# Fetching the next block's metadata and gate rows ahead of the wait for the added rows, in an attention and mixture-of-experts kernel on one core

## The chip, the core and the metric

The kernel runs on one NeuronCore of a Trainium2 chip. The metric is the device time in microseconds of one execution.

## What is computed

`x` has 8 sequences of 512 tokens with 256 features. An attention part (without softmax, with a group norm) and a feed-forward part are each wrapped in a layer norm that is shifted and scaled per sequence, and each is multiplied by a gate per sequence and feature before it is added to `x`. The feed-forward part routes every token to 2 of 8 experts. Cut to what matters here:

```python
x = x + ga * attn(layernorm(x) * (1 + ca) + sa)
h = layernorm(x) * (1 + cb) + sb
logits = h @ gate_w.T
weights, selected = phi_routing(logits)            # the two best of 8 experts
wte = zeros(T, E).at[arange(T)[:, None], selected].add(weights)
for e in range(E):
    u = silu(h @ w1[e].T) * (h @ w3[e].T)          # 256 -> 1024
    y = y + wte[:, e:e + 1] * (u @ w2[e].T)        # 1024 -> 256
x = x + gb * y
```

## The kernel before

The first part of the program (some 250 us) does attention, the second layer norm and the routing. It writes `x` after attention to `out`, and scatters each token's normed row into the regions of its two experts in a DRAM buffer `xg`. A row of `xg` holds 256 features and ten words of metadata: the token's weights for the 8 experts, its row in `out`, and its sequence (the row of the gate table `gbscr`).

The second part runs the experts. Each expert's rows are padded and taken in blocks of 256 rows; where an odd number of 128 is left, the last block of the expert is a *tail block* of 128 rows. In this input there are 35 blocks, 32 full and 3 tails. Loops run over pairs of experts and over an expert's blocks; the engines run the same loops on their own and meet at semaphores that count blocks (`g` is a block's number over all experts). For each block:

- SP loads the 256 features of its rows (`rows`), one block ahead.
- TensorE transposes them (L557), multiplies them by the expert's two up matrices (L574, eight tiles `f`; L612 in a tail block) and multiplies the result by the down matrix (L587; L628 in a tail block). Every product is made of three matmuls, of a high and a low part of each operand. The down product of tile `f` comes three tiles behind the up product. It starts only when VectorE has scaled the block ahead (`y_r`, L583).
- ScalarE makes `sg` (silu) and the high part `hhi`; VectorE makes `hf`, the product of the two up results (L1093), and the low part `hlo` (L1085), which TensorE's down product needs. In an expert's first block ScalarE and VectorE also split the next expert's weights (`whi`, `wlo`).
- VectorE scales the block's result (`gated`, L1108, two instructions, one in a tail block): result times the rows' expert weight (from `meta`) times the rows' gate (`gbr`), into `ysb`. It waits for the gate rows (`gb_ld`) and for TensorE (`y_ps`), and signals `y_r`. Then it goes on to the next block's `hf`: VectorE takes its instructions in order.
- GpSimd (L1223 to L1240) loads the block's metadata (`meta`, L1228), waits for it, loads the gate rows by the sequence numbers in it (`gbr`, two indirect DMAs, L1232), waits for `y_r`, adds the scaled rows to `out` by the row numbers in `meta` (two indirect DMAs that accumulate, L1237), and waits for these to land (`add_st`). The wait is needed before the next adds, as a token's row is added to by two experts. `meta`, `gbr` and `ysb` exist once each.

`hold` is a wait for a semaphore, followed by an increment of a counter that keeps the wait where it is written. All of GpSimd's DMAs go through one queue.

Of the kernel before, what the change touches and what calls it, by code (L numbers as in the profile page):

```python
# [11 lines left out]
I32 = mybir.dt.int32  # L12
# [4 lines left out]
P = 128  # L17
B, S, D = 8, 512, 256
E, F = 8, 1024
# [3 lines left out]
BLK = 256  # L23
NT = BLK // P
# [6 lines left out]
CAP = B * S + BLK  # L31
META = D
TOK, BAT = D + E, D + E + 1
RW = D + E + 2
# [52 lines left out]
def has(b):  # L87

    return not isinstance(b, int) or 0 <= b < B
# [22 lines left out]
def adaln_moe_kernel(nc, x, modc_in, modb_in, attp, cst, we, out):  # L112
    _, CW = constants()
    ctx = ExitStack()
    with ctx:
        def sb(name, shape, dt=F32, stack=ctx):
            return stack.enter_context(nc.sbuf_tensor(name, shape, dt))

        def sem(name):
            return ctx.enter_context(nc.semaphore(name))  # L120
# [3 lines left out]
        gbscr = nc.dram_tensor("gbscr", [B, D], F32, kind="Internal").ap()  # L124
        xg = nc.dram_tensor("xg", [E * CAP, RW], F32, kind="Internal").ap()
# [14 lines left out]
        def c(name):  # L140
            a, n = CW[name]
            return C[:, a:a + n]
# [73 lines left out]
        wlo[1] = sb("wlo1", [P, NCH * WC], F32R)  # L216
        rows = sb("rows", [P, NT, D])
        meta = sb("meta", [P, NT, RW - D])
        xhi = sb("xhi", [P, KH, BLK], F32R)
        xlo = sb("xlo", [P, KH, BLK], F32R)  # L220
        sg = sb("sg", [P, 2, BLK])
# [3 lines left out]
        gbr = sb("gbr", [P, NT, D])  # L225
        ysb = sb("ysb", [P, NT, D])
# [22 lines left out]
        tb_l, tab_r, pad_r, pad_st = (sem(n) for n in ("tb_l", "tab_r", "pad_r", "pad_st"))  # L249
        row_ld, tp_ps, xh_r, xT_r, gu_ps, sg_r, hf_r, hi_r, hs_r = (  # L250
            sem(n) for n in ("row_ld", "tp_ps", "xh_r", "xT_r", "gu_ps", "sg_r", "hf_r", "hi_r", "hs_r"))
        y_ps, y_r, gb_ld, add_st, mt_ld = (sem(n) for n in ("y_ps", "y_r", "gb_ld", "add_st", "mt_ld"))

        def part(tile, table, name):
            at = 0
# [18 lines left out]
        def routed_rows(b, q):  # L274

            return h2_last if isinstance(b, int) and b == B - 1 else h2[q]
# [10 lines left out]
        def hold(eng, s, value):  # L287


            if not (isinstance(value, int) and value <= 0):  # L290
                eng.wait_ge(s, value)
                eng.sem_inc(held, 1)

        def linker(eng, s, b, per, wait_ge=lambda eng, s, v: eng.wait_ge(s, v)):

            n = [0]

            def link(ins):
                n[0] += 1
                assert n[0] <= per  # L300
                ins.then_inc(s, 1)
                wait_ge(eng, s, b * per + n[0])
            return link
# [5 lines left out]
        def slots(b, q):  # L309
            return slot_last if isinstance(b, int) and b == B - 1 else slot[q]  # L310
# [7 lines left out]
        def residual(eng, i, q):  # L318

            hold(eng, mb_ld, i * 16 + 16)  # L320
            eng.tensor_tensor(split(xb(i), a=NJ), split(xb(i), a=NJ),  # L321
                              modb[q][:, 1:2, :].broadcast_to([P, NJ, D]), ALU.add).then_inc(gaob, 1)
# [819 lines left out]
        @block.gpsimd  # L1142
        def _(pool):

            pool.memset(spare[:, 0:1], 0.0).then_inc(hf_r, 4)
            pool.memset(spare[:, 1:2], 0.0).then_inc(y_r, 1)
            pool.memset(spare[:, 2:3], 0.0).then_inc(y_ps, 1)
            pool.memset(spare[:, 3:4], 0.0).then_inc(tp_ps, 1)


            pool.dma_start(base[:, :], cst[:, CW["region"][0]:CW["region"][0] + E]).then_inc(scat, 16)

            def rstd(b, mv, nm, ve, rs, ready, l, done, normed):

                hold(pool, ready, b + 1)
                hold(pool, done, b)
                hold(pool, normed, b)
                pool.tensor_scalar(ve[:, :], mv[:, :, 1], EPS, None, ALU.add).then_inc(l, 1)
                hold(pool, l, b * 2 + 1)
                pool.tensor_tensor(rs[:, :], ve[:, :], c("half"), ALU.pow).then_inc(l, 1)  # L1160
                hold(pool, l, b * 2 + 2)
                pool.tensor_tensor(nm[:, 1, :], nm[:, 0, :], rs[:, :], ALU.mult).then_inc(done, 1)

            def group_norm(i):
                link = linker(pool, gn_l, i, 6, hold)
                hold(pool, g_cp, i + 1)
                link(pool.tensor_tensor(gnt[:, 0, :], gst[:, 0, :], gst[:, 0, :], ALU.mult))
                link(pool.tensor_tensor(gnt[:, 1, :], gst[:, 1, :], gnt[:, 0, :], ALU.subtract))
                link(pool.tensor_scalar(gnt[:, 2, :], gnt[:, 1, :], EPS, None, ALU.add))
                link(pool.tensor_tensor(gnt[:, 3, :], gnt[:, 2, :], c("half")[:, 0:KH], ALU.pow))  # L1170
                link(pool.tensor_tensor(gns[:, 0, :], gnt[:, 3, :], gnw, ALU.mult))
                link(pool.tensor_tensor(gnt[:, 4, :], gst[:, 0, :], gns[:, 0, :], ALU.mult))
                pool.tensor_tensor(gns[:, 1, :], gnb, gnt[:, 4, :], ALU.subtract).then_inc(gn_r, 1)

            def scatter(b, q, lo=0, hi=2 * NJ):

                hold(pool, sl_r, b + 1)
                for n in range(lo, hi):
                    pool.indirect_dma_start(xg, bass.IndirectOffsetOnAxis(ap=slots(b, q)[:, n:n + 1], axis=0),  # L1179
                                            routed_rows(b, q)[:, n % NJ, :], None)\  # L1180
                        .then_inc(scat_end[b - (B - 2)] if isinstance(b, int) and b >= B - 2 else scat, 16)

            def second_rstd(b):
                rstd(b, mv2, nm2, ve2, rs2, bn2, r2l, r2, xn2_r)

            def step(i, q):
                cur, nxt, prv, old, nx2 = has(i), has(i + 1), has(i - 1), has(i - 2), has(i + 2)
                if prv and nxt:
                    second_rstd(i - 1)
                if cur:  # L1190
                    group_norm(i)

                    hold(pool, mb_ld, i * 16 + 16)
                    pool.tensor_tensor(owg[:, :, :], ow, modb[q][:, 0:1, :].broadcast_to([P, KH, D]), ALU.mult)\
                        .then_inc(owg_r, 1)
                if cur and nxt:
                    residual(pool, i, q)
                if nx2:
                    rstd(i + 2, mv1, nm1, ve1, rs1, bn1, r1l, r1, xn_r)
                if isinstance(i, int) and i == B - 1:  # L1200

                    second_rstd(i - 1)
                    pool.wait_ge(scat, 16 + (i - 2) * 128)
                    scatter(i - 2, q, 0, SPLIT)
                    second_rstd(i)
                    scatter(i - 2, q, SPLIT)
                elif old:
                    scatter(i - 2, q)

            pool.wait_ge(c_ld, 16)  # L1210
            rstd(0, mv1, nm1, ve1, rs1, bn1, r1l, r1, xn_r)
            pool.wait_ge(a_ld, 16)
            steps(pool, step, -1, B + 1, 2, B - 3)

            pool.wait_ge(tab_r, 1)
            pool.wait_ge(x1_st, 16 * B)


            pool.wait_ge(scat, 16 + 128 * (B - 2))
            for s in scat_end:  # L1220
                pool.wait_ge(s, 128)

            def expert(e, half, more, full, tail, g0):  # L1223
                hold(pool, pad_st, e * 16 + 16)
                with pool.Fori(0, full + tail) as k:
                    g = g0 + k

                    pool.dma_start(meta[:, :, :], xg[bass.ds(e * CAP + k * BLK, BLK), D:RW].rearrange("(t p) d -> p t d", t=NT))\  # L1228
                        .then_inc(mt_ld, 16)
                    hold(pool, mt_ld, g * 16 + 16)  # L1230
                    for t in range(NT):
                        pool.indirect_dma_start(gbr[:, t, :], None, gbscr,  # L1232
                                                bass.IndirectOffsetOnAxis(ap=meta[:, t, E + 1:E + 2].bitcast(I32), axis=0))\
                            .then_inc(gb_ld, 16)
                    hold(pool, y_r, g + 2)
                    for t in range(NT):
                        pool.indirect_dma_start(out, bass.IndirectOffsetOnAxis(ap=meta[:, t, E:E + 1].bitcast(I32), axis=0),  # L1237
                                                ysb[:, t, :], None, bounds_check=B * S - 1, oob_is_err=False,
                                                compute_op=ALU.add).then_inc(add_st, 16)
                    hold(pool, add_st, g * 32 + 32)  # L1240

            experts(pool, tab, expert)


# [44 lines left out]
```

## Time and profile before

| | |
|---|---|
| median of 3 timed runs | 888.08 us (887.35 to 890.53) |
| span of the profiled execution | 887.3 us |
| TensorE busy (matmuls) | 794.6 us |
| VectorE, ScalarE, GpSimd busy | 489.3, 364.4, 358.4 us |

The page of the profile gives the profiled execution's own time as its span, from the first to the last instruction; no other time is known of that execution. Matmuls overlap and their ends are modelled, so TensorE's busy time tells that it works and not how well. An engine's waits are listed with what ended them; a wait costs time only if the engine that sets the pace is held by it in the end.

### The profile page before, as it was taken

What the parts mean: (1) busy time and instruction counts of PE and PEld (TensorE: products, weight loads), DVE (VectorE), ACT (ScalarE), POOL (GpSimd) and SP (SyncE); (2) the same over time, 40 slices, a digit from 0 to 9 for tenths busy, and PEclk for the clock granted to TensorE, in tenths of its full rate; (3) what the DMA queues carried; (4) which work ended last, traced back from release to release, by engine and by line L of the source; (5) the groups of instructions that cost most, each with busy time, mean ns of one, the idle gap of its engine ahead of it and who ended that gap; (6) DMA issues with size and microseconds to landing.
All of it is one profiled execution on the core that took longest, in us unless ns stands there. A gap on an engine that the chain in (4) does not pass through costs nothing.

```text
span 887.3 us, 17914 instructions
## 1 busy us (share of the span) xinstructions
PE 794.6 (90%) x5848; PEld 733.5 (83%) x5849; DVE 489.3 (55%) x1332; ACT 364.4 (41%) x790; POOL 358.4 (40%) x368
## 2 busy tenths in 40 slices
PE   6988988855589999998999999899999999998994
PEld 4766666633389999988999999799989999988993
DVE  5577888786664464436346544554464465443442
ACT  3345554415344363425345333433454354432341
POOL 1254777766723332433343334233333332433332
PEclk9999999986699999999999999999999999999997
DMA  8501222232762253225324422442262222221221
GB/s 346 192 1 49 98 97 96 96 121 91 238 201 48 49 158 80 47 62 137 80 54 110 107 60 54 106 107 62 46 177 48 49 46 47 42 55 38 36 48 22
DMA packets 42877, 79.87 MB, mean 90 GB/s; under 512 B 6752, under 2 KB 26776, under 8 KB 42592
## 3 DMA queue, kind: packets, MB, share of 16 engines
q0 software_dynamic: 17664, 26.66, 15.5%
q1 hardware_dynamic: 18272, 34.00, 11.7%
q10 hardware_dynamic: 6912, 18.88, 7.1%
q8 instruction: 12, 0.20, 0.1%
q14 instruction: 17, 0.14, 0.1%
HBM read 55.99 MB, written 24.31 MB: 90 GB/s over the span
## 4 chain that ended last, share of the span: by engine, by line
PE 42%; DMA 21%; issue 15%; POOL 9%; DVE 6%; ACT 3%; POOLq 2%; DVEq 0%; SPq 0%; ACTq 0%
PE ps L574 22%; PE ps L587 11%; DMA out<-ysb,meta 8%; DMA gbr<-gbscr,meta 7%; DMA meta<-xg 5%; PE ps L508 2%; POOL xg L1179 2%; POOL X L321 2%; PE ps L546 1%; DVE ysb L1108 1%; POOL out L1237 1%; PE ps L474 1%; ACT xn L662 1%; PE ps L557 1%; POOL rs L1160 1%
## 5 line engine op out<-in xcount | busy, mean ns | idle before, releaser
L574 PE MATMUL ps<-xhi,whi 128*128 128x256 f32 x1024 | 214.4, 291 | 7.9 <-issue 7.9
L574 PE MATMUL ps<-xhi,wlo 128*128 128x256 f32 x1024 | 209.2, 286 | 0.0
L574 PE MATMUL ps<-xlo,whi 128*128 128x256 f32 x1024 | 208.9, 286 | 0.0
L781 ACT ACTIVATE sg<-ps 128x256 f32<-128x256 f32 x256 | 97.5, 381 | 222.7 <-PE ps L574 215.9
L1237 POOL DMA_INDIRECT out<-ysb,meta x70 | 116.6, 1665 | 176.5 <-DVE ysb L1108 161.9
L1093 DVE TENSOR_TENSOR hf<-ps,sg 128x256 f32<-128x256 f32 x256 | 108.1, 422 | 120.5 <-ACT sg L781 111.3
L574 PEld LDWEIGHTS ps<-xhi,whi 128*128 128x128 f32 x1024 | 162.0, 195 | 9.9 <-issue 9.5
L1085 DVE TENSOR_TENSOR hlo<-hf,hhi 128x256 fp32r<-128x256 f32 x256 | 108.7, 425 | 100.2 <-ACT hhi L768 99.3
L574 PEld LDWEIGHTS ps<-xhi,wlo 128*128 128x128 f32 x1024 | 162.1, 194 | 0.0
L574 PEld LDWEIGHTS ps<-xlo,whi 128*128 128x128 f32 x1024 | 161.6, 193 | 0.0
L768 ACT ACTIVATE hhi<-hf 128x256 fp32r<-128x256 f32 x256 | 106.7, 417 | 131.3 <-DVE hf L1093 130.1
L587 PE MATMUL ps<-whi,hhi 128*128 128x256 f32 x512 | 146.0, 285 | 13.8 <-DVE hlo L1085 13.8
L587 PE MATMUL ps<-wlo,hhi 128*128 128x256 f32 x512 | 145.0, 283 | 0.0
L587 PE MATMUL ps<-whi,hlo 128*128 128x256 f32 x512 | 145.0, 283 | 0.0
L1232 POOL DMA_INDIRECT gbr<-gbscr,meta x70 | 70.2, 1003 | 101.6 <-DMA meta<-xg 88.1
L587 PEld LDWEIGHTS ps<-whi,hhi 128*128 128x128 f32 x512 | 98.4, 192 | 15.4 <-DVE hlo L1085 15.4
L587 PEld LDWEIGHTS ps<-whi,hlo 128*128 128x128 f32 x512 | 98.2, 192 | 0.0
L587 PEld LDWEIGHTS ps<-wlo,hhi 128*128 128x128 f32 x512 | 98.1, 192 | 0.0
L1228 POOL DMA_DIRECT2D meta<-xg x35 | 27.9, 797 | 142.5 <-issue 142.5
L1108 DVE SCALAR_TENSOR_TENSOR ysb<-ps,meta,gbr 128x256 f32<-128x256 f32 x67 | 29.5, 480 | 79.9 <-DMA gbr<-gbscr,meta 74.2
L1179 POOL DMA_INDIRECT xg<-h,slot x56 | 56.7, 1012 | 29.1 <-issue 14.9
L971 DVE TENSOR_TENSOR wlo<-raw,whi 128x768 fp32r<-128x768 f32 x64 | 60.8, 955 | 7.4 <-ACT whi L676 7.3
(181 smaller groups left out, 944.2 us busy)
## 6 DMA issues: line engine op xcount, KB each, us to landing
raw<-we ACTq DMA_DIRECT2D x48, 384.0 KB, 3.8
rows<-xg SPq DMA_DIRECT2D x36, 256.0 KB
raw<-we SPq DMA_DIRECT2D x16, 384.0 KB, 5.1
modb<-modscr SPq DMA_DIRECT2D x8, 512.0 KB, 4.4
out<-X SPq DMA_DIRECT2D x8, 512.0 KB, 4.9
X<-x SPq DMA_DIRECT2D x1, 2560.0 KB, 18.3
xg<-padt SPq DMA_DIRECT2D x8, 266.0 KB, 3.2
X<-x SPq DMA_DIRECT2D x3, 512.0 KB, 11.7
```

Source lines behind the costliest of these rows:

```text
L574: mm = pe.matmul(ps[f % 4][:, o:o + BLK], a[:, at:at + P], b_[:, k, :], start=(k == 0 and a is hi and b_ is xhi), stop=(k == KH - 1 and b_ ...
L587: mm = pe.matmul(ps[4 + t][:, 0:D], a[:, f, t * P:(t + 1) * P], b_[:, at:at + D], start=(f == 0 and a is hhi and b_ is hi), stop=(f == NF ...
L768: act.activation(hhi[:, f, :], hf[:, f, :], ACT.Copy).then_inc(hi_r, 1)
L781: act.activation(sg[:, f % 2, :], ps[f % 4][:, 0:BLK], ACT.Silu).then_inc(sg_r, 1)
L971: return dve.tensor_tensor(wlo[dst][:, bass.ds(chunk * WC, WC)], raw[:, bass.ds(chunk * WC, WC)], whi[dst][:, bass.ds(chunk * WC, WC)].bit ...
L1085: dve.tensor_tensor(hlo[:, f, :], hf[:, f, :], hhi[:, f, :].bitcast(F32), ALU.subtract)\
L1093: dve.tensor_tensor(hf[:, f, :], ps[f % 4][:, BLK:2 * BLK], sg[:, f % 2, :], ALU.mult)\
L1108: ins = dve.scalar_tensor_tensor(ysb[:, t, :], ps[4 + t][:, 0:D], meta[:, t, bass.ds(e, 1)], gbr[:, t, :], ALU.mult, ALU.mult)
L1179: pool.indirect_dma_start(xg, bass.IndirectOffsetOnAxis(ap=slots(b, q)[:, n:n + 1], axis=0), routed_rows(b, q)[:, n % NJ, :], None)\
L1228: pool.dma_start(meta[:, :, :], xg[bass.ds(e * CAP + k * BLK, BLK), D:RW].rearrange("(t p) d -> p t d", t=NT))\
L1232: pool.indirect_dma_start(gbr[:, t, :], None, gbscr, bass.IndirectOffsetOnAxis(ap=meta[:, t, E + 1:E + 2].bitcast(I32), axis=0))\
L1237: pool.indirect_dma_start(out, bass.IndirectOffsetOnAxis(ap=meta[:, t, E:E + 1].bitcast(I32), axis=0), ysb[:, t, :], None, bounds_check=B ...
```

## The change

GpSimd's loop is turned by one step. Ahead of the first expert it loads the metadata and the gate rows of block 0. Then, for each block g (`finish`), once VectorE has scaled it: copy the row numbers out of `meta` into a new small tile `rowid` and wait for the copy; issue the load of the next block's metadata into `meta`; issue the two adds of block g, with `rowid` as index; wait for the metadata; issue the two loads of the next block's gate rows; and only then wait for the adds of block g to land. The next block is the same expert's next one, or the first block of the next expert (`pad_st` is then awaited ahead of it). The last block has no next, and only copies and adds.

```diff
+        rowid = sb("rowid", [P, NT], I32)
...
+            def weights_of(first):
+
+                pool.dma_start(meta[:, :, :], xg[bass.ds(first, BLK), D:RW].rearrange("(t p) d -> p t d", t=NT))\
+                    .then_inc(mt_ld, 16)
+
+            def gates(g):
+
+                hold(pool, mt_ld, g * 16 + 16)
+                for t in range(NT):
+                    pool.indirect_dma_start(gbr[:, t, :], None, gbscr,
+                                            bass.IndirectOffsetOnAxis(ap=meta[:, t, E + 1:E + 2].bitcast(I32), axis=0))\
+                        .then_inc(gb_ld, 16)
+
+            def finish(g, following):
+
+
+                hold(pool, y_r, g + 2)
+                pool.tensor_copy(rowid[:, :], meta[:, :, E:E + 1].bitcast(I32).rearrange("p t o -> p (t o)")).then_inc(id_r, 1)
+                hold(pool, id_r, g + 1)
+                if following is not None:
+                    weights_of(following)
+                for t in range(NT):
+                    pool.indirect_dma_start(out, bass.IndirectOffsetOnAxis(ap=rowid[:, t:t + 1], axis=0),
+                                            ysb[:, t, :], None, bounds_check=B * S - 1, oob_is_err=False,
+                                            compute_op=ALU.add).then_inc(add_st, 16)
+                if following is not None:
+                    gates(g + 1)
+                hold(pool, add_st, g * 32 + 32)
+
+            pool.wait_ge(pad_st, 16)
+            weights_of(0)
+            gates(0)
+
             def expert(e, half, more, full, tail, g0):
-                hold(pool, pad_st, e * 16 + 16)
-                with pool.Fori(0, full + tail) as k:
-                    g = g0 + k
-
-                    pool.dma_start(meta[:, :, :], xg[bass.ds(e * CAP + k * BLK, BLK), D:RW].rearrange("(t p) d -> p t d", t=NT))\
-                        .then_inc(mt_ld, 16)
-                    hold(pool, mt_ld, g * 16 + 16)
-                    for t in range(NT):
-                        pool.indirect_dma_start(gbr[:, t, :], None, gbscr,
-                                                bass.IndirectOffsetOnAxis(ap=meta[:, t, E + 1:E + 2].bitcast(I32), axis=0))\
-                            .then_inc(gb_ld, 16)
-                    hold(pool, y_r, g + 2)
-                    for t in range(NT):
-                        pool.indirect_dma_start(out, bass.IndirectOffsetOnAxis(ap=meta[:, t, E:E + 1].bitcast(I32), axis=0),
-                                                ysb[:, t, :], None, bounds_check=B * S - 1, oob_is_err=False,
-                                                compute_op=ALU.add).then_inc(add_st, 16)
-                    hold(pool, add_st, g * 32 + 32)
+                n = full + tail
+                with pool.If(n > 1):
+                    with pool.Fori(1, n) as k:
+                        finish(g0 + (k - 1), e * CAP + k * BLK)
+                if more:
+                    hold(pool, pad_st, e * 16 + 32)
+                    finish(g0 + (n - 1), (e + 1) * CAP)
+                else:
+                    finish(g0 + (n - 1), None)
```

What stands in GpSimd's program is shown at two places. The first is the loop over the blocks of the last expert. Before (a DMA row is written destination, source and index tile; L291 and L1225 are the counting of `hold` and of the loop):

```order
203 L1228 DMA meta<-xg 128x2x10
204 L291 ISA
205 L1232 DMA gbr<-gbscr,meta 128x256 [waits mt_ld]
206 L1232 DMA gbr<-gbscr,meta 128x256
207 L291 REGISTER_ALU
208 L1237 DMA out<-ysb,meta 4096x256 [waits y_r]
209 L1237 DMA out<-ysb,meta 4096x256
210 L291 ISA
211 L1225 ISA [waits add_st]
```

And in the changed kernel, the same loop (its lines are numbered anew, and L292 is `hold`'s count):

```order
248 L1241 COPY rowid<-meta 128x2 [waits y_r]
249 L292 REGISTER_ALU
250 L1226 ISA [waits id_r]
251 L1226 DMA meta<-xg 128x2x10
252 L1246 DMA out<-ysb,rowid 4096x256 x2
253 L292 ISA
254 L1233 DMA gbr<-gbscr,meta 128x256 [waits mt_ld]
255 L1233 DMA gbr<-gbscr,meta 128x256
256 L292 ISA
257 L1260 REGISTER_ALU [waits add_st]
```

The metadata and gate loads, which stood behind the wait for `add_st` of the block ahead and before the wait for `y_r`, now stand between the wait for `y_r` and the wait for `add_st`, the metadata ahead of the adds and the gate rows behind them.

The second place is the end of the program on GpSimd, the last block, which in the kernel before is the last turn of the loop shown above. In the changed kernel it has code of its own:

```order
261 L1241 COPY rowid<-meta 128x2 [waits y_r]
262 L292 REGISTER_ALU
263 L1246 DMA out<-ysb,rowid 4096x256 [waits id_r]
264 L1246 DMA out<-ysb,rowid 4096x256
265 L292 ISA
266 L115 UNCONDITIONAL_BRANCH [waits add_st]
```

Between `y_r` and the last two adds there is now the copy and the wait for it (`id_r`).

## Rows read from the trace of the kernel before

**Rows 1.** The page: its head, and the chain that ended last by engine.

```profile
span 887.3 us, 17914 instructions
PE 794.6 (90%) x5848; PEld 733.5 (83%) x5849; DVE 489.3 (55%) x1332; ACT 364.4 (41%) x790; POOL 358.4 (40%) x368
...
PE 42%; DMA 21%; issue 15%; POOL 9%; DVE 6%; ACT 3%; POOLq 2%; DVEq 0%; SPq 0%; ACTq 0%
```

**Rows 2.** Waits, whole span: total us, times, longest us.

```profile
POOL gbr L1232 <- DMA meta<-xg: 88.1, 34, 5.2
DVE ysb L1108 <- DMA gbr<-gbscr,meta: 74.2, 23, 8.1
...
PE ps L587 <- DVE hlo L1085: 13.8, 8, 2.9
```

**Rows 3.** Timeline of GpSimd, 388 to 406: start, duration, [idle before].

```profile
388.43 1.62 POOL L1237 DMA_INDIRECT out<-ysb,meta  x1 [4.01 <-DVE ysb L1108]
390.35 1.57 POOL L1237 DMA_INDIRECT out<-ysb,meta  x1 [0.30 <-issue]
396.16 0.80 POOL L1228 DMA_DIRECT2D meta<-xg  x1 [4.24 <-issue]
399.20 1.00 POOL L1232 DMA_INDIRECT gbr<-gbscr,meta  x1 [2.25 <-DMA meta<-xg]
400.51 0.95 POOL L1232 DMA_INDIRECT gbr<-gbscr,meta  x1 [0.30 <-issue]
405.48 1.63 POOL L1237 DMA_INDIRECT out<-ysb,meta  x1 [4.02 <-DVE ysb L1108]
```

**Rows 4.** Timeline of VectorE: scaling of the first tail block.

```profile
404.09 0.48 DVE L1108 SCALAR_TENSOR_TENSOR ysb<-ps,meta,gbr 128x256 f32<-128x256 f32 x1 [8.05 <-DMA gbr<-gbscr,meta]
```

**Rows 5.** Busy time by stretch: two undisturbed ones, then those with waits.

```profile
core 0: us, PE busy (x) PEld busy (x) DVE busy (x) ACT busy (x) POOL busy (x), PEclk, DMA share, GB/s
315.74:328.73 12.99, 12.99 (x109) 12.99 (x110) 10.43 (x21) 9.17 (x20) 4.27 (x3) 1.00 0.62 156
833.95:851.62 17.67, 17.67 (x150) 17.65 (x149) 8.28 (x20) 6.91 (x17) 5.95 (x6) 1.00 0.25 45
398.93:435.60 36.67, 32.80 (x257) 32.39 (x257) 19.74 (x41) 16.85 (x38) 12.19 (x10) 0.95 0.46 117
489.27:508.43 19.16, 17.98 (x150) 17.72 (x149) 9.55 (x22) 7.71 (x19) 5.87 (x5) 1.00 0.46 113
560.95:615.92 54.97, 50.78 (x405) 50.17 (x405) 27.64 (x60) 23.34 (x55) 17.84 (x15) 0.97 0.39 93
651.89:673.34 21.45, 19.43 (x151) 19.21 (x149) 9.65 (x22) 7.81 (x19) 7.24 (x6) 0.92 0.42 103
799.09:816.26 17.17, 14.66 (x111) 14.46 (x109) 5.40 (x14) 4.86 (x13) 6.08 (x6) 0.90 0.10 18
```

**Rows 6.** Timeline of TensorE: the expert's first matmul and first down product.

```profile
398.93 0.38 PE L574 MATMUL ps<-xhi,whi 128*128 128x256 f32 x1 [1.14 <-issue]
...
407.82 0.39 PE L587 MATMUL ps<-whi,hhi 128*128 128x256 f32 x1 [2.88 <-DVE hlo L1085]
```

**Rows 7.** Issue to landing, by tile: of the gate rows, then of the adds.

```profile
DMA to landing us min/median/max: 3.0/3.6/4.6
DMA to landing us min/median/max: 2.7/3.9/6.0
```

**Rows 8.** Small operations of GpSimd: busy us, mean ns | idle before.

```profile
L1158 POOL TENSOR_SCALAR ve<-mv 128x4 f32<-128x4 f32 x16 | 8.6, 539 | 26.0 <-DVE nm L845 25.9
...
L1171 POOL TENSOR_TENSOR gns<-gnt,A 128x2 f32<-128x2 f32 x8 | 1.6, 195 | 1.4 <-POOL gnt L1170 1.4
```

More of the change, by code:

```diff
@@ L251, in adaln_moe_kernel @@
             sem(n) for n in ("row_ld", "tp_ps", "xh_r", "xT_r", "gu_ps", "sg_r", "hf_r", "hi_r", "hs_r"))
-        y_ps, y_r, gb_ld, add_st, mt_ld = (sem(n) for n in ("y_ps", "y_r", "gb_ld", "add_st", "mt_ld"))
+        y_ps, y_r, gb_ld, add_st, mt_ld, id_r = (sem(n) for n in ("y_ps", "y_r", "gb_ld", "add_st", "mt_ld", "id_r"))
         def part(tile, table, name):
```

## The prediction

> **What bounds the kernel now.** I read the page first. TensorE is busy for 90% of a span of 887.3 us, yet the chain that ended last spends only 42% of the span on it, and a third on DMA landings and GpSimd [rows 1]. So there are stretches in which something other than matmuls sets the pace, although TensorE rarely looks idle. The list of waits says what it is: VectorE waited 23 times, 74.2 us in total, for the gate rows (`gbr`) before it could scale a block. TensorE itself waited only 8 times, 13.8 us in total, for `hlo`, the product that VectorE makes of the next block's first tile [rows 2]. Most of VectorE's waiting is therefore hidden, and the 74.2 us are not the prize.
>
> The timeline of GpSimd shows why the gate rows are late [rows 3]. One turn of its loop is a chain without overlap: add rows issued at 388.43 and 390.35, their landing awaited, metadata issued at 396.16, its landing awaited, gate rows issued at 399.20 and 400.51, and the next adds at 405.48. That is 17.05 us from first add to first add. VectorE's scaling of the tail block begins at 404.09, after 8.05 us of waiting for those gate rows [rows 4]. An undisturbed full block costs TensorE 17.67 us (the stretch 833.95:851.62, from the transposes of one block's rows to those of the next, with TensorE busy throughout at full clock) [rows 5]. So GpSimd keeps up by 0.6 us per full block, but a tail block is much shorter on TensorE than GpSimd's 17 us, and GpSimd then drags its delay along for several blocks.
>
> What that costs TensorE I read from the five stretches in which its eight waits lie, each from the first L574 of a block, or a block's L557 transposes, to a later block's transposes [rows 5]. The references are 17.67 us per block and, from the first matmul of an expert to the next transposes, 12.99 us (315.74:328.73, no idle time).
> - 398.93:435.60: 36.67 - 12.99 - 17.67 = 6.01 us lost
> - 489.27:508.43: 19.16 - 17.67 = 1.49
> - 560.95:615.92: 54.97 - 12.99 - 2 x 17.67 = 6.64
> - 651.89:673.34: 21.45 - 17.67 = 3.78
> - 799.09:816.26: 17.17 - 12.99 = 4.18
>
> Together 22.1 us. Their idle time is 3.87 + 1.18 + 4.19 + 2.02 + 2.51 = 13.8 us, the same 13.8 as in the list of waits. The other 8.3 us are matmuls that ran slower behind the gaps: the granted clock averages 0.90 to 0.97 in four of the stretches, against 1.00 in the two references, so part of them ran at 1.2 GHz, not 2.4.
>
> **The change part by part.** *Moved:* the metadata load and the two gate-row loads of block g+1 go from behind the landing of block g's adds to between and behind their issue. What leaves the chain is that landing (3.81 us as the chain shows it here; 390.35 to 396.16 with the loop's branch and the load's preparation) and the metadata's landing, which now passes while the adds are issued.
>
> I rebuild the tail block's chain from the same rows. VectorE's signal comes 0.91 us before GpSimd's first add (404.09 + 0.48 to 405.48) [rows 3, 4]; for the block ahead that puts it at 388.43 - 0.91 = 387.52. From there: 0.91 us of preparation, 0.5 for the new copy (below), 1.1 for the metadata issue and the gap behind it (0.80 + 0.30), the second add 1.92 after the first, 1.57 to issue it, about 0.8 of preparation as ahead of today's gate load, the second gate load 1.31 after the first, and 3.58 until it has landed (400.51 to 404.09). Sum 11.7: the gate rows are there at 399.2 instead of 404.09, 4.9 us earlier.
>
> How much is needed? TensorE resumed at 407.82 after waiting 2.88 [rows 6]. So gate rows 2.9 us earlier, by 401.2, would leave nothing to wait for; 2.0 us are to spare. For full blocks the turn of the loop becomes 11.7 plus about 1 for VectorE's two scalings and the signal, 12.7 us, well below 17.67, so no delay is carried from block to block. All eight waits should go, and the slow matmuls behind them: **minus 22.1 us**. The next bound is TensorE's own 17.67 per block, with its short gaps at a change of expert (1.14 us at 398.93 [rows 6]), which nothing here touches.
>
> The bounds: the metadata wait has been up to 5.2 us [rows 2], which is 5.2 + 0.8 from its issue at 388.9, until 394.9: 1.4 us after the adds are issued (393.5), so 0.6 beyond the preparation. A gate load has taken up to 4.6 us to land instead of 3.6 [rows 7]. Both at once eat 1.6 of the 2.0 us.
>
> *Queues:* the moved loads pass nothing on SP's queue. On GpSimd's own queue the metadata now stands ahead of two adds and the gate rows behind them. Adds landed 3.9 us after issue in the median, 6.0 at most [rows 7]. In the new order the second gate load is issued 1.57 + 0.8 + 1.31 = 3.7 us after the second add, so the adds have mostly landed by then, and I charge nothing. [...]
>
> *Added:* a copy of two indices per partition on GpSimd, which the next step waits for. No row shows this copy; GpSimd's nearest small operations are 195 ns (128x2) and 539 ns (128x4) [rows 8], plus a hand-over. I take 0.5, since the smaller has the copy's shape, with 0.3 and 0.9 as ends. It lies beside TensorE's work in 34 of 35 blocks. The wait for it holds GpSimd's own queue alone, and the adds behind it. Only behind the last block is there no cover: **plus 0.5 us**. The new branch per expert runs after the gate rows are issued, with some 5 us of slack in a 17.67 us block. One gate load issued ahead of the first expert instead of inside it is the same work at the same place: nothing.
>
> Sum: 887.3 - 22.1 + 0.5 = 865.7 us for the profiled execution. The median of the timed runs lies 0.8 above that span (888.08), so I forecast **866.5 us**.
>
> **The rivals.** *A: gate rows wait for the adds in the queue.* If gate rows start only once the adds have landed, and those take the longest time shown, they start at 391.95 + 6.0 = 397.95 and land 4.6 later at 402.6 (391.95 being the second add's issue in my rebuilt chain). That is 1.4 us later than the 401.2 needed. Behind three tails, with the same again for the slow clock, that is 3 x 2.8 = 8.4 us: 875. For it: one queue; against: the medians. *B: VectorE's weight splitting is the cause.* Half of the eight waits come right behind an expert's first block, in which VectorE also splits the next expert's weights. If only the three waits right behind tails are the gate rows' doing, 2.9 + 2.4 + 2.5 = 7.8 of 13.8 us are won, 12.5 of the 22.1: 876. Against it: 315.74:328.73 is such a block, VectorE is busy for 10.43 of 12.99 us there, and TensorE does not pause [rows 5]. *C: the loads come early but TensorE's gaps stay,* because another wait of the same size stands behind (the expert's change on VectorE): within 0.5%, about 885. Against it: the rows name the gate rows. *D: slower.* Adds and gate rows, now in flight together, stretch each other. The point from which it decides: the gate rows' landing must grow from 3.6 to over 8.6 us, so that the loop's 12.7 exceeds 17.67; at 9.6 each of 35 blocks loses 1 us: 901. Against it: the longest landing of either is 6.0.
>
> **How the numbers follow.** Forecast 0.78 (its own range 862.5 to 870: the copy's ends, and 3 us either way for how long the slow clock lasted), A 0.09, B 0.05, C 0.04, D 0.04. The range 862.5 to 876 takes in the forecast, A and B. A change below 0.5% (4.4 us) can hardly be told from none here. Faster: forecast, A and B, 0.92; same: C, 0.04; slower: D, 0.04.
>
> **What would show it.** In the profile after: the adds at GpSimd follow VectorE's signal by about 2.5 us, with the metadata issue ahead of them and the gate rows right behind; VectorE's wait for gate rows falls from 74.2 us to a few, at the tails alone; TensorE's wait for `hlo` falls from 13.8 us to near 0; granted clock is 1.00 in the stretches that had 0.90. Wrong would be: TensorE still waiting in those blocks for `hlo`, a gate-row landing of 6 us or more, or the first tail's scaling no earlier than 3 us before its present place behind the block ahead.

## The result: 861.1 us instead of 889.3, and more than the late gate rows account for

The changed kernel takes 861.11 us in the median of 4 runs (858.75 to 862.02), the kernel before, run beside it, 889.31 (887.35 to 892.14). The ratio is 0.9683, with a 95% interval of 0.9659 to 0.9707. The forecast was 866.5 us, with a range of 862.5 to 876.0: the way was right, and the time lies 1.4 us below the range. One execution of a later run (32 more bytes ahead of `xhi` alone) took 985.66 us at a granted clock of 0.745, in a slower state, and is left out of its median below.

The page of the changed kernel, its head and its chain by engine (the rows that answer to [rows 1]):

```profile
span 860.2 us, 17933 instructions
PE 781.1 (91%) x5848; PEld 722.5 (84%) x5849; DVE 494.3 (57%) x1332; ACT 369.1 (43%) x790; POOL 365.6 (42%) x403
...
PE 78%; POOL 8%; issue 5%; DVE 4%; ACT 2%; DMA 1%; POOLq 0%; SPq 0%; DVEq 0%; ACTq 0%
```

The chain is now TensorE's: 78% of the span instead of 42%, and DMA landings have left it (1% instead of 21%). The waits (total us, times, longest us), against [rows 2]:

```profile
POOL rowid L1241 <- DVE ysb L1109: 305.1, 35, 12.9
...
DVE ysb L1109 <- DMA gbr<-gbscr,meta: 8.0, 3, 2.9
...
POOL gbr L1233 <- DMA meta<-xg: 4.1, 1, 4.1
```

VectorE waits for gate rows 3 times and 8.0 us, not 23 times and 74.2 us; GpSimd is the one that now waits, for VectorE, once per block. A wait of TensorE for `hlo` behind late gate rows does not occur any more; what is left, 1.4 us inside the three tail blocks (L629), was there before as well. GpSimd's timeline at the first tail block, which answers to [rows 3] (start, duration, idle before):

```profile
386.85 0.19 POOL L1241 COPY rowid<-meta 128x2 int32<-128x2 int32 x1 [9.37 <-DVE ysb L1109]
387.89 0.75 POOL L1226 DMA_DIRECT2D meta<-xg  x1 [0.86 <-POOL rowid L1241]
388.94 1.65 POOL L1246 DMA_INDIRECT out<-ysb,rowid  x1 [0.30 <-issue]
390.90 1.57 POOL L1246 DMA_INDIRECT out<-ysb,rowid  x1 [0.30 <-issue]
392.77 1.02 POOL L1233 DMA_INDIRECT gbr<-gbscr,meta  x1 [0.30 <-issue]
394.10 0.97 POOL L1233 DMA_INDIRECT gbr<-gbscr,meta  x1 [0.31 <-issue]
398.50 0.19 POOL L1241 COPY rowid<-meta 128x2 int32<-128x2 int32 x1 [3.43 <-DVE ysb L1109]
```

And VectorE's scaling of that block and of the block ahead, against [rows 4]:

```profile
385.80 0.87 DVE L1109 SCALAR_TENSOR_TENSOR ysb<-ps,meta,gbr 128x256 f32<-128x256 f32 x2 [0.56 <-PE ps L588]
397.85 0.48 DVE L1109 SCALAR_TENSOR_TENSOR ysb<-ps,meta,gbr 128x256 f32<-128x256 f32 x1 [2.54 <-DMA gbr<-gbscr,meta]
```

From VectorE's signal (385.80 + 0.87 = 386.67) to the tail's scaling it is 11.2 us; the forecast had rebuilt 11.7. The chain is the one drawn up, each link within 0.5 us; the largest miss is the preparation ahead of the first gate load, 0.30 us instead of 0.8.

The stretches with waits, bounded by the same instructions as in [rows 5] (us, then busy time of each engine, granted clock, DMA share, GB/s):

```profile
core 0: us, PE busy (x) PEld busy (x) DVE busy (x) ACT busy (x) POOL busy (x), PEclk, DMA share, GB/s
398.21:428.36 30.15, 30.15 (x256) 30.13 (x257) 19.86 (x41) 17.38 (x38) 13.17 (x12) 1.00 0.57 143
481.43:499.05 17.62, 17.62 (x150) 17.59 (x149) 9.91 (x22) 8.14 (x19) 6.30 (x6) 1.00 0.54 130
551.58:599.13 47.55, 47.55 (x405) 47.54 (x406) 28.17 (x60) 24.28 (x55) 19.71 (x18) 1.00 0.47 108
634.65:652.24 17.59, 17.59 (x151) 17.59 (x150) 9.91 (x22) 8.14 (x19) 6.28 (x6) 1.00 0.54 129
776.78:789.60 12.82, 12.82 (x111) 12.82 (x109) 5.67 (x14) 5.20 (x13) 6.41 (x6) 1.00 0.17 30
```

TensorE has no idle time in them, and the granted clock is 1.00 in all five. Together they take 125.7 us instead of 149.4, 23.7 less, where the forecast had 22.1. And there is the surprise: the first is 30.15 us, while the forecast's 12.99 + 17.67 would be 30.66, with nothing left to wait for. Undisturbed stretches show it plainly. First the kernel before, the first expert's second block, and all from there to the last block's transposes (*the whole stretch* below); then the changed kernel, the same two, and a block of the last expert between them:

```profile
275.05:292.75 17.70, 17.70 (x150) 17.70 (x149) 8.27 (x20) 6.91 (x17) 5.87 (x6) 1.00 0.25 45
275.05:869.27 594.22, 573.27 (x4622) 564.85 (x4621) 293.11 (x637) 242.71 (x573) 202.90 (x166) 0.99 0.33 72
```

```profile
275.11:292.50 17.39, 17.39 (x150) 17.39 (x149) 8.27 (x20) 6.91 (x17) 6.38 (x6) 1.00 0.27 46
807.19:824.82 17.63, 17.63 (x151) 17.59 (x149) 8.28 (x20) 6.91 (x17) 6.17 (x6) 1.00 0.25 45
275.11:842.43 567.32, 559.72 (x4623) 553.03 (x4622) 297.78 (x637) 247.48 (x573) 209.22 (x198) 1.00 0.35 76
```

A block without any wait, TensorE busy all through at full clock and with the same matmuls, takes 17.39 us instead of 17.70 in the first expert, and it is much the same in experts 2, 4 and 6 (17.37 to 17.45 instead of 17.70 to 17.79); in the odd experts it takes 17.59 to 17.66 instead of 17.65 to 17.70. Of the 26.9 us by which the whole stretch became shorter, 22.1 are the forecast's, and about 5 are left for this. The experiments ask where it comes from.

### The profile page after: what moved, and what is told of

It is laid out like the page before. It is cut to its first block, busy times and chain, and to the rows that moved or that the text cites. A ratio compares the mean times of both kernels' runs of the same rounds, so it can differ in the third digit from the quotient of the medians.

```text
span 860.2 us, 17933 instructions
## 1 busy us (share of the span) xinstructions
PE 781.1 (91%) x5848; PEld 722.5 (84%) x5849; DVE 494.3 (57%) x1332; ACT 369.1 (43%) x790; POOL 365.6 (42%) x403
## 4 chain that ended last, share of the span: by engine, by line
PE 78%; POOL 8%; issue 5%; DVE 4%; ACT 2%; DMA 1%; POOLq 0%; SPq 0%; DVEq 0%; ACTq 0%
PE ps L575 42%; PE ps L588 21%; POOL xg L1180 4%; PE ps L509 3%; PE ps L613 2%; PE ps L558 2%; PE ps L475 2%; PE ps L457 1%; POOL X L322 1%; POOL rs L1161 1%; PE ps L547 1%; DVE h L1029 1%; PE ps L629 1%; PE ps L445 1%; ACT xn L663 1%
## 5 line engine op out<-in xcount | busy, mean ns | idle before, releaser
L575 PE MATMUL ps<-xhi,whi 128*128 128x256 f32 x1024 | 210.8, 288 | 8.3 <-issue 8.3
L575 PE MATMUL ps<-xlo,whi 128*128 128x256 f32 x1024 | 206.1, 283 | 0.0
L575 PE MATMUL ps<-xhi,wlo 128*128 128x256 f32 x1024 | 205.8, 283 | 0.0
L575 PEld LDWEIGHTS ps<-xhi,whi 128*128 128x128 f32 x1024 | 158.3, 191 | 10.1 <-issue 9.9
L575 PEld LDWEIGHTS ps<-xlo,whi 128*128 128x128 f32 x1024 | 158.6, 190 | 0.0
L575 PEld LDWEIGHTS ps<-xhi,wlo 128*128 128x128 f32 x1024 | 158.5, 191 | 0.0
L1241 POOL COPY rowid<-meta 128x2 int32<-128x2 int32 x35 | 6.5, 185 | 305.1 <-DVE ysb L1109 305.1
L1246 POOL DMA_INDIRECT out<-ysb,rowid x70 | 115.3, 1647 | 22.4 <-issue 21.5
L1233 POOL DMA_INDIRECT gbr<-gbscr,meta x70 | 73.3, 1046 | 25.1 <-issue 21.0
L677 ACT ACTIVATE whi<-raw 128x768 fp32r<-128x768 f32 x64 | 53.2, 836 | 0.0
```

Source lines behind the costliest of these rows:

```text
L575: mm = pe.matmul(ps[f % 4][:, o:o + BLK], a[:, at:at + P], b_[:, k, :], start=(k == 0 and a is hi and b_ is xhi), stop=(k == KH - 1 and b_ ...
L677: act.activation(whi[dst][:, bass.ds(chunk * WC, WC)], raw[:, bass.ds(chunk * WC, WC)], ACT.Copy)\
L1233: pool.indirect_dma_start(gbr[:, t, :], None, gbscr, bass.IndirectOffsetOnAxis(ap=meta[:, t, E + 1:E + 2].bitcast(I32), axis=0))\
L1246: pool.indirect_dma_start(out, bass.IndirectOffsetOnAxis(ap=rowid[:, t:t + 1], axis=0), ysb[:, t, :], None, bounds_check=B * S - 1, oob_is ...
```

## The experiments

The runs come in three groups, each on one chip with the kernel before timed beside them; the chip of the result above and of its two traces is not on record.

The suspect is in the diff's first line. The new tile `rowid` is allocated between `meta` and `xhi`; it takes 32 bytes with its alignment, so `xhi`, `xlo`, `sg`, `hf`, `hhi`, `hlo`, `gbr` and `ysb` all lie 32 bytes further on. Two theories: *placement* (TensorE's operands lie elsewhere, and the same matmuls run quicker) and *order* (GpSimd's new order of loads does it).

**The shift alone.** The kernel before, with an unused tile:

```diff
         meta = sb("meta", [P, NT, RW - D])
+        room = sb("room", [P, NT], I32)
```

> The kernel before, with one unused tile of 8 bytes behind meta, which moves xhi, xlo, sg, hf, hhi, hlo, gbr and ysb up by 32 bytes, to where they lie in the changed kernel. Theory placement (undisturbed blocks got shorter, 17.70 to 17.38 us in the first expert, because these tiles moved): the first expert's blocks (turns from 275 to 310 us) take 17.38 again, and the time falls by 2 to 5 us against before; less than the 5.8 us that 16 blocks x 0.3 and 16 x 0.06 give, as GpSimd still holds TensorE. Rival, order (the blocks got shorter because of GpSimd's new order of loads): blocks stay at 17.70, time within 1 us of before.

Measured: 890.9 us against 893.94 for before on the same chip, ratio 0.9963 (0.9946 to 0.9979). The first expert's block:

```profile
276.45:293.84 17.39, 17.39 (x150) 17.39 (x149) 8.29 (x20) 6.91 (x17) 6.01 (x5) 1.00 0.26 46
```

17.39 us with GpSimd's old order: the place of the tiles makes the blocks shorter, and *order* falls. The time fell by 3.0 us, less than the blocks gave, because late gate rows still hold TensorE, and for longer: VectorE waits 108.2 us for them and TensorE 22.4 us for `hlo`, against 74.2 and 13.8 in the trace of before (total us, times, longest us). Whether the shorter blocks do that, by leaving GpSimd's loop less slack, or the chip, this run does not tell apart.

```profile
DVE ysb L1109 <- DMA gbr<-gbscr,meta: 108.2, 30, 10.1
...
PE ps L588 <- DVE hlo L1086: 22.4, 9, 4.9
```

**The order alone.** The changed kernel with `rowid` allocated behind all other tiles:

```diff
-        rowid = sb("rowid", [P, NT], I32)
 ...
         ysb = sb("ysb", [P, NT, D])
+        rowid = sb("rowid", [P, NT], I32)
```

> The changed kernel with the new tile rowid allocated behind all others, so that the other tiles lie where they lay before. Placement: undisturbed blocks take 17.65 to 17.72 again, time 865 to 868 (861.1 plus 16 x 0.3 plus 16 x 0.06 = 866.9, about the forecast), TensorE still not waiting for hlo. Order: blocks at 17.38 to 17.62, time 861 within 1.

Measured: 867.8 us, ratio 0.9708 (0.9687 to 0.9729). TensorE does not wait for `hlo`, and the first expert's second block and the last expert's last one are as in the kernel before:

```profile
275.71:293.43 17.72, 17.72 (x151) 17.72 (x150) 8.27 (x20) 6.91 (x17) 6.13 (x6) 1.00 0.27 45
829.31:846.97 17.66, 17.66 (x151) 17.64 (x150) 8.28 (x20) 6.91 (x17) 6.12 (x6) 1.00 0.26 45
```

So placement again, from the other side.

**Only the metadata early.** The changed kernel with the gate loads put back behind the landing of the adds:

```diff
-                if following is not None:
-                    gates(g + 1)
                 hold(pool, add_st, g * 32 + 32)
+                if following is not None:
+                    gates(g + 1)
```

> The changed kernel, with the gate loads put back behind the wait for the adds' landing (only the metadata load goes ahead of the adds). Theory of the forecast (what counts is that the gate rows land by 2.9 us earlier than before at a tail): the second gate load is issued some 4 us later than in the changed kernel, VectorE waits about 6 us at the three tails instead of 2.5, TensorE waits 0.5 to 1.5 us for hlo behind each tail, and nowhere else, time 864 to 868. Rival (the early metadata gives nothing, all comes from not waiting for the adds): the gain over before is less than half of the changed kernel's, 876 or more, with TensorE's waits for hlo also in full blocks.

Measured: 864.45 us, ratio 0.9674 (0.9652 to 0.9697), against the changed kernel's 0.9683 and 0.9681 (below), which come from other groups: the times do not show a difference. The traces do, a small one: the whole stretch takes 569.9 us (274.10:843.99), 2.6 more than in the changed kernel. The trace also shows how early the gate rows must be. VectorE's scaling of the first tail block, and TensorE's waits in the experts' part:

```profile
399.78 0.48 DVE L1109 SCALAR_TENSOR_TENSOR ysb<-ps,meta,gbr 128x256 f32<-128x256 f32 x1 [5.56 <-DMA gbr<-gbscr,meta]
```

```profile
PE ps L588 <- DVE hlo L1086: 1.5, 3, 0.6
```

VectorE waits 5.6 us there, and TensorE waits behind the three tails alone, 0.4 to 0.6 us each. From VectorE's signal (384.89 + 0.88 = 385.77) to this scaling it is 14.0 us; the forecast's point from which nothing would be left to wait for is 401.2 - 387.52 = 13.7. So the gate rows are 0.3 us too late by the forecast, and 0.5 by the trace. Most of the gain is already had by taking the metadata's load out of the chain. This is also the test of rival A: with the gate rows behind the adds' landing in every block it priced the loss at 8.4 us. Here the three stretches behind the tails (397.12:428.09, 551.18:599.75 and 777.52:791.03) take 0.8, 1.0 and 0.7 us more than in the changed kernel, 2.5 in all, and the granted clock stays at 1.00 in them.

**Other places.** With 32 unused bytes ahead of `whi1` and 32 more ahead of `xhi`, both weight buffers lie at a multiple of 64 bytes:

```diff
+        room = sb("room", [P, NT], I32)
         whi[1] = sb("whi1", [P, NCH * WC], F32R)
 ...
         rowid = sb("rowid", [P, NT], I32)
+        room2 = sb("room2", [P, NT], I32)
```

> The changed kernel with 32 unused bytes ahead of whi1 and 32 more ahead of xhi, so that both weight buffers lie at a multiple of 64 bytes and xhi, xlo, hhi and hlo 32 beyond one; in the changed kernel only the first buffer (experts 0, 2, 4, 6) lies so to them. Placement, if it is weights and activations lying differently within 64 bytes that is quick: blocks of the odd experts go from 17.60 to 17.40, 16 x 0.2 = 3.2 us less than the changed kernel, 858. If only the place of the activations counts, or the buffers differ for another reason: odd experts stay at 17.60, 861.

Measured: 865.1 us, ratio 0.9675 (0.9654 to 0.9695). The odd experts' blocks stayed near 17.6, as the second expectation had it, but the even ones went back to 17.7, which neither foresaw, and the time missed both (858, 861). The blocks (the first expert's second block, the last expert's last):

```profile
275.08:292.76 17.68, 17.68 (x151) 17.68 (x150) 8.28 (x20) 6.91 (x17) 6.13 (x6) 1.00 0.28 45
827.76:845.35 17.59, 17.59 (x150) 17.59 (x149) 8.28 (x20) 6.92 (x17) 6.12 (x6) 1.00 0.25 45
```

So the rule by 64 bytes is wrong. The next group, on another chip, began with the changed kernel as it is.

> The changed kernel once more, beside the others of this group. Placement and order are separate terms: it lies 4 us below the kernel with rowid behind all tiles (867.8 on the chip of the first group), at about 864 if the chip is the same; ratio to before 0.967 to 0.970. If the placement were worth nothing in time, it would lie within 1 us of that kernel.

Measured: 861.94 us, ratio 0.9681 (0.9659 to 0.9703), within the expected ratio; the expected time was for the chip of the first group, and this is another. Against 0.9708 with `rowid` last, from the other group, the difference in ratio is worth 2.4 us, with overlapping intervals: the times alone do not settle the placement's worth, the blocks do.

With 32 more bytes ahead of `xhi` alone (`room` behind `rowid`):

> The changed kernel with 32 more unused bytes ahead of xhi: activations at 64 modulo 128 bytes, weights of even experts at 0, of odd experts at 32. Theory relation (quick where activations lie 32 bytes behind the weights modulo 128): odd experts' undisturbed blocks go from 17.60 to 17.40, even ones' from 17.40 back to 17.65 or 17.70; time as the changed kernel within 2 us. Theory activations alone (what counts is their own place, and 32 modulo 128 is the quick one): both at 17.65 or more, 3 to 5 us slower.

Measured: 859.49 us, ratio 0.9643 (0.9622 to 0.9663). For the blocks both expectations missed: even experts stayed quick and odd ones slow.

```profile
274.95:292.26 17.31, 17.31 (x150) 17.30 (x149) 8.30 (x20) 6.90 (x17) 6.13 (x6) 1.00 0.27 46
823.51:841.12 17.61, 17.61 (x150) 17.61 (x149) 8.28 (x20) 6.91 (x17) 6.12 (x6) 1.00 0.27 45
```

So a fixed distance of 32 bytes is not the rule either. With both buffers at the same places as those of the even experts in the changed kernel (weights at 128, activations at 160, modulo 256 bytes):

```diff
+        room = sb("room", [P, 24], I32)
         whi[1] = sb("whi1", [P, NCH * WC], F32R)
 ...
         rowid = sb("rowid", [P, NT], I32)
+        room2 = sb("room2", [P, 40], I32)
```

> The changed kernel with 96 unused bytes ahead of whi1 and 160 ahead of xhi, so that both weight buffers lie at 128 modulo 256 and the activations at 160, as those of the even experts do in the changed kernel. Relation (odd experts' blocks are slower only because their weights lie elsewhere to the activations): all undisturbed full blocks take 17.40, 3 us less than the changed kernel. Rival (the two buffers differ for another reason, such as the place in the program's code): odd experts stay at 17.60, time unchanged.

Measured: 858.78 us, ratio 0.9640 (0.9624 to 0.9657), 3.2 us below the changed kernel in the same group. The last expert's last block is as quick as the first expert's:

```profile
274.85:292.23 17.38, 17.38 (x150) 17.38 (x149) 8.35 (x20) 6.92 (x17) 6.12 (x6) 1.00 0.28 46
820.02:837.42 17.40, 17.40 (x151) 17.40 (x150) 8.28 (x20) 6.91 (x17) 6.12 (x6) 1.00 0.26 46
```

So in the changed kernel odd experts are slower only for where their weights lie. Which places are quick, and why, stays open: by weights and activations modulo 128 bytes, blocks took 17.7 at (0, 0), 17.66 at (32, 0), 17.4 at (0, 32), 17.6 at (32, 32), 17.3 to 17.4 at (0, 64), 17.6 at (32, 64), 17.7 at (0, 96) and 17.5 to 17.6 at (64, 96). All tiles behind `meta` moved together in these runs, so which of them counts was not separated either.

**The copy.** The changed kernel, without the copy and its wait in the last block alone, where the adds take their row numbers from `meta` (cut to the copy):

```diff
-                pool.tensor_copy(rowid[:, :], ...).then_inc(id_r, 1)
-                hold(pool, id_r, g + 1)
                 if following is not None:
+                    pool.tensor_copy(rowid[:, :], ...).then_inc(id_r, 1)
+                    hold(pool, id_r, g + 1)
                     weights_of(following)
```

> The changed kernel without the copy, and the wait for it, in the last block alone (its adds take their row numbers from meta, which is not loaded anew there). The forecast put the copy's cost at 0.5 us, with 0.3 and 0.9 as ends, on the path of the last block alone: from VectorE's signal to the first add 0.9 us instead of 1.2, the time 0.3 to 0.5 us below the changed kernel, less than the interval. If the copy cost more than its row shows, 1 us or more.

Measured: 860.15 us, ratio 0.9652 (0.9636 to 0.9669), not to be told from the changed kernel's 0.9681 (0.9659 to 0.9703). In the trace, from the last block's transposes to the end it is 17.42 us instead of 17.81, and from VectorE's last signal to the first add 0.90 instead of 1.26: the copy cost 0.4 us there.

**Before once more, and the order alone once more,** with the best of the above beside them, on a third chip.

> The kernel before once more, for a second trace of it. The forecast took the loss to late gate rows, 22.1 us, from one execution. Theory one size (that loss is the same in every execution): TensorE's waits for hlo 13 to 15 us, and the last turn some 594 us behind the second. Rival (the loss moves from execution to execution with the landing times of GpSimd's DMAs, since every turn of the loop waits for three of them in a row): waits for hlo and the lost time differ by several us from the first trace, in step with the landings.

Measured: 887.4 us, ratio 1.0006 (0.9986 to 1.0026), as it must be; span 884.9 us. TensorE's waits in the experts' part:

```profile
PE ps L587 <- DVE hlo L1085: 13.1, 8, 2.9
```

The waits are of one size: 13.1 us in 8 waits, not 13.8. The time lost behind them is not: the whole stretch takes 590.7 us instead of 594.2. The forecast's five stretches take 147.0 us here, 2.4 less, nearly all of it in the fourth, where TensorE's wait was 1.2 us instead of 2.0 and the granted clock stayed at 1.00 (it was 0.92, and 21.45 us, in [rows 5]). Another 1.5 us lie at the change from expert 5 to 6, where TensorE idles for 1.91 us in both traces, behind no late gate rows. The fourth stretch, and then that change here and in the first trace of before:

```profile
653.29:672.43 19.14, 17.93 (x151) 17.71 (x150) 9.55 (x22) 7.70 (x19) 6.33 (x6) 1.00 0.44 114
707.75:727.58 19.83, 17.92 (x150) 17.72 (x149) 12.91 (x26) 10.89 (x24) 6.84 (x6) 1.00 0.19 38
```

```profile
708.69:730.00 21.31, 19.40 (x150) 19.20 (x149) 13.11 (x26) 10.88 (x24) 8.14 (x7) 0.92 0.20 40
```

So the forecast's 22.1 us came from an execution with more slow matmuls than this one. Over the groups the kernel before took 889.3, 893.9, 890.5 and 887.1 us in the median.

> The changed kernel with rowid behind all other tiles once more: the new order without the new places. Its ratio to before was 0.9708 (0.9687 to 0.9729). If the order alone is worth what the forecast's rows said (22 us of 888), 0.973 to 0.977; if before loses more in its usual executions than in the profiled one, 0.970 to 0.972 again. With the kernel of the next run it also gives what places and the last copy are worth together: 0.007 to 0.008 between them, 6 to 7 us.

Measured: 865.75 us, ratio 0.9761 (0.9736 to 0.9785), span 864.0. The order alone is worth 20.9 us in the spans (884.9 to 864.0) and 21.4 in the medians (887.14 to 865.75). The five stretches take together, as they do with the order alone in the first group (127.55):

```profile
sum 127.54, PE 127.54 PEld 127.52 DVE 73.84 ACT 62.94 POOL 51.60; mean PE 25.51 PEld 25.50 DVE 14.77 ACT 12.59 POOL 10.32
```

That is 21.9 us less than in the forecast's trace (149.4) and 19.5 less than in the second trace of before (147.0). In the first group the order alone was worth 26.1 us (893.94 to 867.8). The changed order moved by 2 us between the two chips, the kernel before by 7. Why before was slower on the other chip was not settled: no trace of it was taken there, and in the one trace of the old order from that chip, with the shift alone, the shorter blocks are mixed in.

> The changed kernel with the places of both weight buffers and the activations as the even experts have them (96 and 160 unused bytes) and without the copy in the last block. If the two add up: 858.8 minus 0.4, 858.4, ratio to before 0.963 to 0.965, below both kernels. If one undoes the other, as the changed kernel, 0.968.

Measured: 858.34 us, ratio 0.9667 (0.9644 to 0.9689) against a before of 887.14: as expected if the two add up, but the copy's 0.4 us is less than the noise, so this does not show it. It is 7.4 us below the kernel with the order alone in the same group, a little more than the 6 to 7 expected. The ratios expected were reckoned from another chip's before and missed; the time was met. It and the kernel with the same places alone (858.78) are the quickest of this study.

## Why the prediction was wrong, point by point

- **What held TensorE: right.** Late gate rows reached TensorE through VectorE, in eight waits with slow matmuls behind them. All eight are gone, the clock is 1.00 in the four stretches where it was 0.90 to 0.97, and VectorE still waits at the three tails alone.
- **The rebuilt chain: right.** 11.2 us from signal to gate rows instead of 11.7; the signal to the first add 2.3 instead of "about 2.5"; what the gate rows needed (2.9 us earlier) is borne out by the run with the gate loads late, where they come 0.3 us after that point and TensorE waits 0.5.
- **The gain from the order, minus 22.1 plus 0.5: right in size.** With the old places it is 20.9 to 21.4 us on one chip and 26.1 on another; in the five stretches alone, 21.9 or 19.5 by the trace of before that is taken. That the kernels with the order alone took 865.75 and 867.8 us, around the forecast of 866.5, is in part luck: their spans, 864.0 and 864.8, are 0.9 to 1.7 below the forecast's 865.7, and the term for the time around the span, too small by 1.0, hides that.
- **The step that failed:** "The next bound is TensorE's own 17.67 per block, with its short gaps at a change of expert (1.14 us at 398.93 [rows 6]), which nothing here touches." The change did touch it. The sum counted `rowid` as a copy and as nothing else; as an allocation it moved TensorE's operands by 32 bytes, and a block came to 17.4 us in even and 17.6 in odd experts. Neither a rival nor an end of the range allowed for that. In the traces that is 4.0 to 5.4 us of the whole stretch (571.3 with the order alone, twice; 567.3 and 565.9 in the changed kernel, of which the first has the slow clock at the change from expert 5 to 6 and the others do not). Taken off the forecast, that leaves some 862.
- **The time around the span: too small.** The forecast added 0.8 us to the span, from the median of three. The profiled run of the changed kernel took 862.02 us with a span of 860.2, so 1.8, and in the profiled runs of the experiments it is 1.7 to 1.9.
- **The copy: right.** 0.4 us on the last block's path, of 0.3 to 0.9.
- **The queue, charged at nothing: right in size, not in its reason.** The forecast had the second gate load issued 3.7 us after the second add, "so the adds have mostly landed by then". At the first tail it came 3.2 us after (390.90 to 394.10), and by the median of 3.8 us that add landed at 394.7, behind the issue of both gate loads. The gate rows' landing was the same all the same. Of the gate rows, then of the adds in the changed kernel, against [rows 7]:

```profile
DMA to landing us min/median/max: 3.0/3.6/5.6
DMA to landing us min/median/max: 2.7/3.8/6.2
```

The gate rows' median is the 3.6 us of before, and also the 3.6 of the run that issues them only after the adds have landed; only the longest grew, from 4.6 to 5.6.
- **The rivals.** A was overpriced: even with the gate rows behind the adds' landing in each block, the stretches behind the tails lost 2.5 us, not 8.4. B, C and D did not come: no waits stayed in the blocks behind weight splitting, and the landings hardly stretched.

## What to carry to other kernels

A loop on a helper engine that awaits several transfers in a row can hide behind full blocks, as here, and cost much behind a short one. Loads for the next block that can go ahead of the wait for this block's stores should; here the metadata's load, the first link of the chain, brought most of the gain. The gain can be read from the bound engine's own waits and the slow matmuls behind them, not from the long waits of the engines between. A new tile is also a shift of every tile allocated behind it: where TensorE sets the pace, compare the length of an undisturbed block before and after, and put new small tiles last if only the order is to be tested. Once the waits were gone, the places of the operands were worth another 3 us.

## What the runs showed of the hardware that was not expected

The same matmuls at a granted clock of 1.00, with no wait, ran up to 2.4% slower or quicker with where their operands start in SBUF: the blocks shown, of 144 matmuls and 4 transposes, took 17.31 to 17.72 us. For one placement it repeats: 17.72 and 17.76 us for the first expert's block with the order alone, on two chips. No rule modulo 64 or 128 bytes that was tried held.

The same idle time of TensorE did not always bring the slow clock. At the change from expert 5 to 6 it idled for 1.9 us in every trace; in six of the thirteen traces the granted clock of that turn was 0.92 and it took 21.0 to 21.3 us, in the other seven it was 1.00 and the turn took 19.5 to 19.8 us. In the changed kernel both occurred: 21.12 us (687.47:708.59) in one trace, 19.57 us (687.73:707.30) in the other.
